# Token lists of a routed layer: twelve wide comparisons and products against 192 short ones with a scalar per partition

**Profiler page.** How to read it: one execution, slowest core, us unless ns; L and a number is a source line. 1 busy time by engine, 2 the same in 40 slices (tenths; PEclk the granted TensorE clock), 3 DMA queues, 4 the chain that set the end, 5 groups by cost and what they waited for, 6 DMA issues and landing times.

```text
span 893.9 us, 13063 instructions
## 1 busy us (share of the span) xinstructions
PE 569.6 (64%) x3721; PEld 408.4 (46%) x3723; DVE 427.1 (48%) x1630; ACT 347.7 (39%) x712; POOL 307.7 (34%) x287
## 2 busy tenths in 40 slices
PE   2577722124676654777899995149898898898600
PEld 1344401123344332333334444039888898888600
DVE  2686526677122226888436565862222222232275
ACT  3666320003332223444355441016554555554353
POOL 2131130000677862323001111015555555655322
PEclk9676565557777876888899996579999999999955
DMA  6000057000233334000000000001111111111243
GB/s 152 0 25 25 26 147 308 0 0 7 37 43 43 43 31 140 24 25 0 1 1 24 25 25 24 0 10 36 43 35 38 41 39 40 38 39 38 71 134 102
DMA packets 50675, 42.06 MB, mean 47 GB/s; under 512 B 12337, under 2 KB 46762, under 8 KB 50122
## 3 DMA queue, kind: packets, MB, share of 16 engines
q1 hardware_dynamic: 38938, 25.55, 9.3%
q0 software_dynamic: 10816, 15.74, 8.3%
q10 hardware_dynamic: 880, 0.27, 0.1%
HBM read 26.13 MB, written 15.42 MB: 46 GB/s over the span
## 4 chain that ended last, share of the span: by engine, by line
PE 40%; DVE 20%; issue 17%; POOL 8%; ACT 7%; DMA 4%; another core or an unknown queue 2%; ACTq 1%; DVEq 0%; POOLq 0%; SPq 0%
PE bank L1734 10%; PE bank L1743 7%; POOL rstd L663 3%; POOL sum_dram L651 3%; PE bank L1527 2%; DMA arena<-x1row_dram,idx 1%; DVE st L1161 1%; PE bank L1437 1%; ACT xnf L743 1%; DVE arena L1115 1%; DVE arena L1385 1%; PE bank L1436 1%; PE bank L1469 1%; PE bank L1632 1%
## 5 line engine op out<-in xcount | busy, mean ns | idle before, releaser
L1734 PE MATMUL bank<-arena 128*128 128x128 f32 x1136 | 146.0, 281 | 5.8 <-issue 5.7
L1734 PEld LDWEIGHTS bank<-arena 128*128 128x128 f32 x1136 | 138.1, 197 | 8.5 <-issue 7.4
L663 POOL TENSOR_TENSOR rstd<-ve,mhalf 128x4 f32<-128x4 f32 x40 | 54.2, 1355 | 213.3 <-DVE ve L1169 177.4
L1385 DVE TENSOR_TENSOR arena<-arena,bank 128x512 f32<-128x512 f32 x71 | 48.8, 688 | 145.1 <-ACT arena L893 44.2
L698 POOL DMA_INDIRECT y_dram<-arena,sidx x71 | 70.0, 986 | 83.7 <-DVE arena L1390 72.5
L898 ACT ACTIVATE arena<-wgu 128x1024 f32 x71 | 75.0, 1057 | 50.1 <-PE bank L1734 26.4
L692 POOL DMA_INDIRECT arena<-x3row_dram,gidx x71 | 68.7, 968 | 66.5 <-DVE gidx L1370 45.2
L1743 PE MATMUL bank<-w,arena 128*128 x568 | 79.2, 284 | 15.2 <-DVE arena L1385 14.9
L1743 PEld LDWEIGHTS bank<-w,arena 128*128 128x128 f32 x568 | 70.6, 195 | 19.4 <-issue 19.4
L639 POOL DMA_INDIRECT arena<-x1row_dram,idx x32 | 31.0, 968 | 109.0 <-DMA idx<-list_dram 99.5
L651 POOL DMA_INDIRECT sum_dram<-arena,idx x32 | 50.5, 1578 | 16.0 <-DVE arena L1154 8.1
(11 more groups left out here) (293 smaller groups left out, 1086.5 us busy)
## 6 DMA issues: line engine op xcount, KB each, us to landing
wgu<-in_wgu SPq DMA_DIRECT2D x1, 4096.0 KB, 12.3
xnf<-y_dram SPq DMA_DIRECT2D x16, 256.0 KB, 3.1
X<-in_x SPq DMA_DIRECT2D x8, 256.0 KB, 5.2
x1row_dram<-row SPq DMA_DIRECT2D x8, 256.0 KB, 2.4
sum_dram<-zero POOLq DMA_DIRECT2D x8, 256.0 KB, 5.7
w<-in_w SPq DMA_DIRECT2D x1, 2048.0 KB, 16.7
acc<-sum_dram SPq DMA_DIRECT2D x8, 256.0 KB, 2.9
w<-in_wd SPq DMA_DIRECT2D x1, 2048.0 KB, 9.9
```

What stands on the lines that cost most here:

```text
L663: nc.gpsimd.tensor_tensor(rstd[:, u], ve[:, u], mhalf[:, 0:J], ALU.pow).then_inc(done, 1)
L1385: nc.vector.tensor_tensor(gl[:, m.pair], sgl[:, m.pair], bank[3 + m.pair][:], ALU.mult).then_inc(f_gated, 1)
L1734: last = nc.tensor.matmul(bank[first + m.pair][:, h * P:(h + 1) * P], wnow[:, m.pair, at_:at_ + P], xrT[:, m.ring], start=True, stop=True)
```

**Old kernel.**

| what | value |
|---|---|
| median of 3 runs | 895.72 us (889.23 to 899.88) |
| profiled execution, own time | 895.71 us |
| its span | 893.9 us |
| mean granted clock of TensorE | 0.794 of full speed |
| busy: PE / DVE / ACT / POOL | 64% / 48% / 39% / 34% |

**Task.**

```python
def _L1_ffn_ref(x, Wg, Wu, Wd, Wr):
    router_probs = jax.nn.softmax(flat @ Wr, axis=-1)
    topk_vals, topk_idx = jax.lax.top_k(router_probs, TOP_K)          # TOP_K = 2
    topk_vals = topk_vals / jnp.sum(topk_vals, axis=-1, keepdims=True)
    combine = jnp.sum(jax.nn.one_hot(topk_idx, N_EXPERTS) * topk_vals[..., None], axis=1)
    for e in range(N_EXPERTS):
        gated = jax.nn.silu(flat @ Wg[e]) * (flat @ Wu[e])
        output = output + combine[:, e:e + 1] * (gated @ Wd[e])
```

**Modification.** Twelve wide instructions on VectorE, three for each quarter (one-hot of tiles, one-hot of places, product with the column's number), become 192 short ones, three for each column, each comparing the row of numbers 0, 1, 2, ... with one slot value per partition. The two for the tiles multiply in the same instruction, one by the partition's number plus 1 (a second scalar per partition), one by 128 times the column's number (a constant). The bare one-hot and ScalarE's product are gone, so the moving operand of the 64 matmuls has 2 x 71 columns and not 3 x 71. As the sum of the first matrix is zero exactly where a slot is unused, the padding is put in by a comparison with zero, and the steps behind the sums are five and not six. The slot values stay float32 and not bfloat16.

```diff
-        one_hi = part(T * P, 3 * T * NT, BF16).rearrange("p (c k t n) -> p c k t n", c=2, k=3, t=T)
+        one_hi = part(T * P, 2 * T * NT, BF16).rearrange("p (c k t n) -> p c k t n", c=2, k=2, t=T)
+        slotf = sb("slotf", [P, 2, 2, T])
@@ ScalarE @@
-            for q, (c, t) in enumerate(QUARTERS):
-                act.wait_ge(r_one_hots, LEAD + 2 * q + 1)
-                nc.scalar.activation(one_hi[:, c, 1, t].rearrange("p t n -> p (t n)"),
-                                     one_hi[:, c, 0, t].rearrange("p t n -> p (t n)"), ACT.Copy,
-                                     scale=pcol[:, 0:1]).then_inc(r_places, 1)
@@ VectorE @@
-            nc.vector.tensor_copy(choice_b[:], choice128[:])
...
-            do(nc.vector.tensor_copy(slot_b[:], sloti[:]))
+            do(nc.vector.tensor_copy(slotf[:], sloti[:]))
...
             for q, (c, t) in enumerate(QUARTERS):
-                nc.vector.tensor_tensor(one_hi[:, c, 0, t], across(slot_b[:, 0, c, t], NT), along(iota_tb[:, 0:NT]),
-                                        ALU.is_equal).then_inc(r_one_hots, 1)
-                nc.vector.tensor_tensor(one_lo[:, c, t], across(slot_b[:, 1, c, t], P), along(iota_tb[:]), ALU.is_equal)
-                dve.wait_ge(r_one_hots, LEAD + 2 * q + 1)
-                nc.vector.tensor_tensor(one_hi[:, c, 2, t], one_hi[:, c, 0, t], across(choice_b[:, c, t], NT),
-                                        ALU.mult).then_inc(r_one_hots, 1)
+                for n in range(t.start, t.stop):
+                    nc.vector.tensor_scalar(one_lo[:, c, n], iota_tb[:], slotf[:, 1, c, n:n + 1], None, ALU.is_equal)
+                    nc.vector.tensor_scalar(one_hi[:, c, 0, n], iota_tb[:, 0:NT], slotf[:, 0, c, n:n + 1], pcol[:, 1:2],
+                                            ALU.is_equal, ALU.mult)
+                    last = nc.vector.tensor_scalar(one_hi[:, c, 1, n], iota_tb[:, 0:NT], slotf[:, 0, c, n:n + 1],
+                                                   float(P * (T * c + n)), ALU.is_equal, ALU.mult)
+                last.then_inc(r_one_hots, 1)
 
             dve.wait_ge(r_added, LEAD + 1)
             ch.begin(0, 0)
-            do(nc.vector.tensor_tensor(sif[:], bank[3][:, 0:NT], slot_pad[:], ALU.mult))
-            do(nc.vector.tensor_tensor(sif[:], slot_pad[:], sif[:], ALU.subtract))
+            do(nc.vector.scalar_tensor_tensor(sif[:], bank[3][:, 0:NT], 0.0, slot_pad[:], ALU.is_equal, ALU.mult))
+            do(nc.vector.tensor_tensor(sif[:], sif[:], bank[3][:, 0:NT], ALU.add))
             do(nc.vector.tensor_tensor(sif[:], sif[:], bank[3][:, NT:2 * NT], ALU.add))
-            do(nc.vector.tensor_tensor(sif[:], sif[:], bank[3][:, 2 * NT:3 * NT], ALU.add))
-            do(nc.vector.tensor_copy(sidx1[:], sif[:]))
+            do(nc.vector.tensor_scalar(sidx1[:], sif[:], -1.0, None, ALU.add))
@@ TensorE @@
             for q, (c, t) in enumerate(QUARTERS):
-                pe.wait_ge(r_places, LEAD + q + 1)
-                pe.wait_ge(r_one_hots, LEAD + 2 * q + 2)
+                pe.wait_ge(r_one_hots, LEAD + q + 1)
                 for n in range(t.start, t.stop):
-                    last = nc.tensor.matmul(bank[3][:, 0:3 * NT].rearrange("p (k n) -> p k n", k=3), one_lo[:, c, n],
+                    last = nc.tensor.matmul(bank[3][:, 0:2 * NT].rearrange("p (k n) -> p k n", k=2), one_lo[:, c, n],
                                             one_hi[:, c, :, n], start=(q == 0 and n == 0),
                                             stop=(q == len(QUARTERS) - 1 and n == T - 1))
```

More of the change, by code:

```diff
@@ L105, in program @@
         LATER = ("blk", "tri", "bits", "low_bit", "iota", "pcol", "tile128", "emask", "wqkv", "gamma", "wo", "wr",
-                 "sums_of", "pairs_of", "one_row", "form_main", "form_rest", "form_pair", "form_one", "mask_head", "tri128", "iota_t", "slot_pad", "choice128", "rev8")
+                 "sums_of", "pairs_of", "one_row", "form_main", "form_rest", "form_pair", "form_one", "mask_head", "tri128", "iota_t", "slot_pad", "rev8")
         X = sb("X", [P, NB, CH, W])
@@ L181, in program @@
         iota = sb("iota", [P, 32])
-        pcol = sb("pcol", [P, 1])
+        pcol = sb("pcol", [P, 2])
         tile128 = sb("tile128", [P, T])
@@ L204, in program @@
         one_lo = part(0, T * P, BF16).rearrange("p (c t n) -> p c t n", c=2, t=T)
-        one_hi = part(T * P, 3 * T * NT, BF16).rearrange("p (c k t n) -> p c k t n", c=2, k=3, t=T)
-        iota_tb = part(T * P + 3 * T * NT, P // 2, BF16)
-        slot_b = part(T * P + 3 * T * NT + P // 2, 2 * T, BF16).rearrange("p (k c t) -> p k c t", k=2, c=2)
-        choice_b = part(T * P + 3 * T * NT + P // 2 + 2 * T, T, BF16).rearrange("p (c t) -> p c t", c=2)
+        one_hi = part(T * P, 2 * T * NT, BF16).rearrange("p (c k t n) -> p c k t n", c=2, k=2, t=T)
+        iota_tb = part(T * P + 2 * T * NT, P // 2, BF16)
+        slotf = sb("slotf", [P, 2, 2, T])
         wqkv = sb("wqkv", [P, NKV + P])
@@ L239, in program @@
         slot_pad = sb("slot_pad", [P, NT])
-        choice128 = sb("choice128", [P, 2, T])
         rev8 = sb("rev8", [P, E1])
@@ L328, in program @@
         r_one_hots = sem("r_one_hots")
-        r_places = sem("r_one_hots_times_places")
         r_added = sem("r_one_hots_added")
@@ L519, in _ @@
                          tri128=tri128, iota_t=iota_t,
-                         slot_pad=slot_pad, choice128=choice128, rev8=rev8, blk=blk, tri=tri, bits=bits, low_bit=low_bit,
+                         slot_pad=slot_pad, rev8=rev8, blk=blk, tri=tri, bits=bits, low_bit=low_bit,
                          iota=iota, pcol=pcol, tile128=tile128, emask=emask)
@@ L1817 @@
         "iota": np.repeat(np.arange(32, dtype=np.float32)[None], P, axis=0),
-        "pcol": np.arange(P, dtype=np.float32)[:, None],
+        "pcol": np.arange(P, dtype=np.float32)[:, None] + np.arange(2, dtype=np.float32)[None],
         "tile128": np.repeat(P * np.arange(T, dtype=np.float32)[None], P, axis=0),
@@ L1837 @@
         "iota_t": np.repeat(np.arange(P, dtype=np.float32)[None], P, axis=0),
-        "slot_pad": (2 * T * P + np.arange(NT)[None] * P + np.arange(P)[:, None]).astype(np.float32),
-        "choice128": np.repeat((np.arange(T)[None] + T * np.arange(2)[:, None]).astype(np.float32)[None] * P, P, axis=0),
+        "slot_pad": (2 * T * P + np.arange(NT)[None] * P + np.arange(P)[:, None] + 1).astype(np.float32),
         "rev8": np.repeat(np.arange(E1, 0, -1, dtype=np.float32)[None], P, axis=0),
```

**Estimate beforehand.** The prediction took VectorE alone to set the pace where the change acts, with everything after waiting for its lists. It summed 895.7 + 16 (short instructions) - 0.7 (shorter steps, narrower tail) = 911 us, range 904 to 917.

**Outcome.** Change in run time: +1.6%.

The kernel after takes 910.28 us (median of 10 runs, 904.72 to 914.61) against 895.82 us before (10 runs). The ratio is 1.0164, with a 95% interval of 1.013 to 1.0198, so 11.6 to 17.7 us more. The forecast was 911 us. Ratios and intervals here leave out runs in the slow state and are not the quotients of the medians beside them.

The account below looks back on a forecast made before the run.

Parts of the forecast that it names:

- 16 us of loss: VectorE's stretch: 64 columns of short instructions, likeliest 35 us, against 18.96 us for the wide chain, adding about 16 us.
- That VectorE alone sets the pace there, and that all after it waits: Stage of comparisons and products: VectorE's gapless 18.96 us chain sets the pace; gathers and experts wait, so added time reaches the end.
- The price of a short instruction: Three VectorE instructions per column: 0.17 to 0.20, 0.20 to 0.23 and 0.15 to 0.18 us; 64 columns 33 to 39 us.
- What comes back: Behind the comparisons: 0.3 us from the shorter steps behind the sums, perhaps 0.4 us from TensorE's narrower tail.
- The way to the other side: VectorE's short instructions: several bf16 elements a cycle, scalar load hidden, about 0.09 us each; 17 us replaces 18.96, time 893 us.

**Why the prediction was right.**

The prediction said 911 us, from 904 to 917; measured are 910.28 us against 895.82 us before.

The main cause of the slowdown is that 192 short VectorE instructions stand in place of 12 wide ones on the chain that sets the end, and each short one has a start (time that it holds the engine beyond its elements) of 0.13 to 0.19 us. From the first comparison to TensorE's last quarter of matmuls the trace shows 33.37 us in place of 19.04 us, and with the wide instructions and ScalarE's products put back, while the narrower matmuls and the five steps of the change stayed, that stretch was 19.04 us again and the kernel took 895.76 us (ratio to the kernel before 0.9957, interval 0.9918 to 0.9996).

That 911 and 910.28 us lie so close is in part luck. Forecast were 16 us of loss and 0.7 us back, 15.3 us in all; the traces show 14.33 us of loss and 1.11 us back, 13.2 us. The timed difference, 14.5 us, fell between the two, and its interval (11.6 to 17.7 us) holds both.

- **That VectorE alone sets the pace there, and that all after it waits.** Right. VectorE had no idle time in the stretch before or after, the stage up to the first gather grew by 13.23 us, and what follows it up to the final sums took 250.37 us before and 250.67 us after. ScalarE's products, which the change dropped, had run beside VectorE: in the kernel before the last one was done at 591.82 us, VectorE's own product that the matmuls waited for began only at 592.67 us.
- **The price of a short instruction**, estimated from starts of other instructions of the kernel before: one with a scalar per partition and 8 elements held the engine 0.14 us, four 128-wide ones with two scalars 0.26 us each, all in float32. The estimate was 0.52 to 0.61 us for the three of a column, likeliest 35 us for 64 columns. Measured: 33.37 / 64 = 0.52 us, made of 0.163 us (128 wide; forecast 0.17 to 0.20), 0.209 us (71 wide, two scalars; 0.20 to 0.23) and 0.147 us (71 wide, one scalar; 0.15 to 0.18). So two of the three prices lay just under their ranges, and the term came out at the lower end, 1.6 us under the likeliest. Widening the places to 256 numbers showed what the elements cost: 128 more took 33 ns, so of the 0.163 us about four fifths are start. By the Trainium skill, page "VectorE: DVE Perf Modes", section "The perf-mode tier table (the rule you actually need)", `tensor_scalar` on bf16 in SBUF runs at 4 elements a cycle; the 33 ns for 128 elements agree, as they make 4.0 elements in the 1.04 ns that the wide instructions take for one.
- **What comes back.** Forecast were 0.3 us from one step fewer and 0.4 us from TensorE's narrower tail. The tail fell from 2.89 to 2.07 us, 0.8 us; with only the two matrices and the five steps, the stage fell by 1.11 us. The term was 0.4 us too small and mattered little. Both tails ran at or near the lower of TensorE's two clock levels (granted 0.54 and 0.50 of full speed); an earlier group of the same sixteen wider matmuls took 1.66 us at full speed, so in another execution this gain can be gone.
- **The way to the other side**, short instructions of 0.09 us each that would end at 893 us, did not come about. It had the first half right: 128 elements took 33 ns, several at a time. The second half, a load of the scalar hidden behind the instruction before, is what failed: making the third instruction's constant a second scalar per partition lengthened it by 0.061 us, in full, 64 times; and comparing the places without such a scalar, as a tensor of one value repeated, held the engine 0.202 us for 128 elements, and at 1.04 ns an element that leaves a start of only 0.07 us.

The loss is uneven. With the 128-wide place comparisons alone made short, the stage was 1.67 us longer (25.42 us against 23.75 us) and the kernel's time, 897.28 us, could not be told from before (ratio 1.0015, 0.9968 to 1.0062). The wide instructions run at one element in 1.04 ns with 0.07 us of start: 2048 elements held the engine 2.20 us, 1136 held it 1.25 us. So a row of 128 costs 0.14 us wide and 0.163 us short, a row of 71 costs 0.08 us wide and 0.15 or 0.21 us short. The fewer elements a short instruction has, the worse the exchange. Why a wide one gets only one element in 1.04 ns although all is bf16 no run here shows. By the Trainium skill, same page, section "What auto-detection actually checks", the two-at-a-time mode of 16-bit data wants every tensor at step ±1; the wide comparisons read a value repeated along the row, a step of 0, and their 1.04 ns an element agrees: products of two float32 tensors in the kernel before took 1.04 ns an element as well.

What stays open: the timed difference is 14.5 us (11.6 to 17.7) and the stage accounts for 13.2 us. The 1.2 us between them are within the interval, and the time up to the stage moves by several microseconds from run to run (its start lay between 572.50 and 581.53 us in seven kernels with nearly the same work ahead of it), so their cause stays open.

**What to carry to other kernels.**

Price a stream of short instructions by the distance of starts, and look for that distance in the kernel's own trace: one instruction of the same kind (one scalar per partition, only 8 elements) already gave 0.14 us against the 0.13 us of start found. Short instructions with a scalar per partition replace a wide one with a repeated operand only where the row is long: here at 0.13 us + 0.26 ns an element against 1.04 ns an element, the two are even at about 0.13 / (1.04 - 0.26) x 1000 = 170 elements, an estimate from these runs; at 71 they cost 1.9 times as much with one scalar (0.147 us against 0.08 us) and 2.7 times with two. Folding a multiplication into a comparison cost nothing that shows when its factor was a constant (0.147 us with it at 71 elements, 0.163 us without it at 128), and 0.061 us when its factor came from memory.

**What the runs showed of the hardware.**

- A VectorE instruction with one scalar per partition in SBUF held the engine 0.13 us beyond its elements, one with two such scalars 0.19 us, one with two tensors and none 0.07 us (here the elements are taken at 1.04 ns each).
- An odd row of 71 bf16 elements was no slower than expected of its length: with one scalar it held the engine 0.147 us, against 0.163 us for 128 elements, 16 ns for 57 elements more, where 128 more took 33 ns. The two also differ in the multiplication, so the row's length was not tested by itself.
- Sixteen matmuls in a row with 142 moving bf16 columns took 2.07 us at a granted clock of 0.50; with 213 columns they took 3.01 us at 0.50 and 1.66 us at 1.00. The means over the stage, 322 ns (142 columns) and 337 ns (213) for one, hide this: the second mixes both levels, and the pipelined ends are modelled.
- In the kernel before, TensorE waited 1.7 to 3.1 us between its groups of matmuls and was granted 0.50, 1.00, 0.60 and 0.54 in the four; in the kernel after it waited 6.24 us between them and was granted 0.50 in all four. VectorE set the pace, so only the last group's clock counts for the time.
